# Forward and reverse scans in one stream of 32 chunks, and the scan's output projection in one stage with the input stage of the attention that follows

**Trace summary.** How to read it: one execution, slowest core, us unless ns; L and a number is a source line. 1 busy time by engine, 2 the same in 40 slices (tenths; PEclk the granted TensorE clock), 3 DMA queues, 4 the chain that set the end, 5 groups by cost and what they waited for, 6 DMA issues and landing times. The chain is left out here.

```text
span 8599.0 us, 133275 instructions
## 1 busy us (share of the span) xinstructions
PE 7649.1 (89%) x38899; PEld 3079.3 (36%) x38900; DVE 7351.8 (85%) x10758; ACT 5097.1 (59%) x7698; POOL 3712.1 (43%) x1828
## 2 busy tenths in 40 slices
PE   6999999989898888888888888888779999999899
PEld 3333333335543333333333333333443333333355
DVE  6988888958868999999979999999458988988588
ACT  3577777762256666666656555555224777777622
POOL 0010111000018999999969999999300010011000
PEclk8899999989999999999999999999987999999899
DMA  6101111012262222222233333333561011011122
GB/s 174 17 20 19 19 21 25 13 45 75 67 234 85 83 82 83 83 83 82 82 100 101 101 99 101 101 97 100 166 196 29 20 19 20 19 19 19 37 72 65
DMA packets 542812, 617.68 MB, mean 72 GB/s; under 512 B 195969, under 2 KB 353921, under 8 KB 538081
## 3 DMA queue, kind: packets, MB, share of 16 engines
q1 hardware_dynamic: 537568, 576.35, 22.8%
q0 software_dynamic: 4608, 33.56, 1.9%
HBM read 411.41 MB, written 163.76 MB: 67 GB/s over the span
## 5 line engine op out<-in xcount | busy, mean ns | idle before, releaser
L833 DVE TENSOR_REDUCE ffn_att_mx<-psum 128x1 f32<-128x512 f32 (+3 forms) x4608 | 2725.7, 653 | 354.9 <-PE psum L674 199.4
L794 ACT ACTIVATE ffn_att_e<-psum,unscale 128x1024 f32<-128x1024 f32 (+3 forms) x2560 | 2378.7, 985 | 750.0 <-PE psum L739 744.0
L641 POOL TENSOR_SCALAR_AFFINE_SELECT ffn_att_e<-ffn_att_e 128x512 f32<-128x512 f32 x512 | 326.1, 637 | 3007.8 <-ACT ffn_att_e L794 3007.8
L674 PE MATMUL psum<-ffn_att_k,ffn_att_q 48*128 48x512 f16 (+3 forms) x5120 | 1433.5, 366 | 173.5 <-DMA ffn_att_v<-v 58.1
L1697 POOL TENSOR_TENSOR scan_r_h<-scan_r_h,scan_r_cs 128x1024 f32<-128x1024 f32 x512 | 1207.7, 2451 | 148.2 <-ACT scan_r_state L1860 144.7
L1697 POOL TENSOR_TENSOR scan_f_h<-scan_f_h,scan_f_cs 128x1024 f32<-128x1024 f32 x512 | 1204.7, 2446 | 117.0 <-ACT scan_f_state L1860 114.8
L705 PE MATMUL psum<-ffn_att_e,ffn_att_v 128*32 128x512 f32 (+3 forms) x10240 | 1234.2, 555 | 8.0 <-ACT ffn_att_o L809 2.6
L1776 PE MATMUL psum<-scan_f_h,ident 128*128 128x512 f32 x2048 | 1002.5, 630 | 83.9 <-POOL scan_f_h L1697 83.4
L1776 PE MATMUL psum<-scan_r_h,ident 128*128 128x512 f32 x2048 | 980.6, 620 | 75.3 <-POOL scan_r_h L1697 74.5
L1900 ACT ACTIVATE psum<-scan_r_dt,scan_r_an 128x512 f32<-128x512 f32 x1024 | 698.0, 682 | 460.2 <-DVE scan_r_h L1992 460.0
L674 PEld LDWEIGHTS psum<-ffn_att_k,ffn_att_q 48*128 48x128 f16 x5120 | 394.5, 94 | 1554.0 <-DVE ffn_att_mx L833 1268.3
(11 more groups left out here) (261 smaller groups left out, 9895.2 us busy)
## 6 DMA issues: line engine op xcount, KB each, us to landing
scan_f_cs<-scan_f_bcd SPq DMA_DIRECT2D x264, 256.0 KB, 3.1
scan_r_cs<-scan_r_bcd SPq DMA_DIRECT2D x264, 256.0 KB, 3.2
scan_f_bs<-scan_f_bcd SPq DMA_DIRECT2D x82, 256.0 KB, 3.4
scan_r_bs<-scan_r_bcd SPq DMA_DIRECT2D x82, 256.0 KB, 3.4
scan_f_win<-xp SPq DMA_DIRECT2D x18, 1036.0 KB, 6.7
scan_r_win<-xp SPq DMA_DIRECT2D x18, 1036.0 KB, 7.0
mamba_out_ys<-yz SPq DMA_DIRECT2D x18, 1024.0 KB, 7.3
scan_r_yi<-y SPq DMA_DIRECT2D x17, 1024.0 KB, 9.3
```

The costliest lines, as they stand in the source:

```text
L674: ins = nc.tensor.matmul(psum[:, turn, j * w:(j + 1) * w], q[at, i // HALF, pair, i % HALF * P:(i % HALF + 1) * P], k[at, c * P:c * P + w] ...
L794: nc.scalar.activation(E[:, s % PB, 2 * hp:2 * hp + 2, off:CH], psum[:, 2 * hp:2 * hp + 2, off:CH], ACT.Exp, scale=unscale[:, 0:1]).then_i ...
L833: nc.vector.reduce_max(mx[:, hh * 2 + pairs[0]:hh * 2 + pairs[1], i // HALF, i % HALF, c // TT], psum[:, turn, 0:(pairs[1] - pairs[0]) * w ...
```

**Timings so far.**

| what | value |
|---|---|
| median of 3 runs | 8606.55 us |
| profiled execution: its own time, and its span | 8600.78 us, 8599.0 us |
| mean granted TensorE clock | 0.951 |
| busy over the span: PE, DVE, ACT, POOL | 89%, 85%, 59%, 43% |
| forward scan phase: first to last scan on DVE | 2611.33 to 4302.74 us |
| reverse scan phase: first to last scan on DVE | 4375.99 to 6101.67 us |
| `mamba_out`: PE matmuls, busy | 512, 121.5 us |
| `mamba_out`: first to last addition on DVE | 6134.01 to 6275.73 us |
| diagonals of the reverse convolution, 16 products on DVE | 8.33 us |
| 6150 to 6200 us (`mamba_out`): granted clock, DMA share, GB/s | 0.98, 0.78, 226 |
| 6300 to 6350 us (`ffn_in`): granted clock, DMA share, GB/s | 0.94, 0.63, 190 |

**Reference program.**

```python
def mamba_branch(xz, ...):                       # D_INNER 512, D_STATE 16
    x, z = split(xz)
    x = silu(causal_conv4(x, conv_w) + conv_b)
    dt, Bm, Cm = split(x_proj_w @ x)
    dt = softplus(dt_w @ dt + dt_b);  A = -exp(A_log)
    h_t = exp(dt_t * A) * h_{t-1} + (dt_t * x_t) * B_t      # for each of 512 x 16 states
    return (sum_n h_t * C_t + D * x) * silu(z)

def mamba(x):
    xz = in_proj_w @ layernorm_affine(x)
    y_f = mamba_branch(xz, weights_f)
    y_r = mamba_branch(xz[..., ::-1], weights_r)[..., ::-1]
    return x + out_proj_w @ (y_f + y_r)

def attention_input(x):                          # the start of ffn
    n = rmsnorm(layernorm(x)) * attn_norm_w
    return wq @ n, wk @ n, wv @ n

x = x + 0.5 * ffn(layernorm(x))
x = x + mamba(layernorm(x))
x = x + 0.5 * ffn(layernorm(x))
```

**Patch.** The two calls of `mamba_scan` become one phase `mamba_scans` with 32 chunks, 16 forward and then 16 reverse. The weights of both directions are loaded and prepared at its start. Eight chunks around the turn (12 to 19) are written out, the others run in loops; a chunk before the turn prepares inputs with the reverse weights where they are for chunk 16 or later. In the reverse half the addition of the forward y moves from state 1 to state 9 of the chunk, and the load of the next y from state 5 to state 11.

`mamba_out` and the second `ffn_in` become one phase. The sum `x2` stays in SBUF as the input of the statistics and is also stored for the last residual; the load of it is gone. PE runs the output projection of chunk i+2 between the q projection of chunk i and the turn of chunk i+1. The output weights are the first load of the phase, and the load of chunk i+4 is issued when chunk i+2 has been added. The first `ffn_in` is as it was.

```diff
-def mamba_scan(nc, tag, psum, ident, reverse, xp, zs, y_other, y_out, conv_w, conv_b, xprojT, dtT, dt_b, a_log, d_w, B, S):
+def mamba_scans(nc, tag, psum, ident, xp, zs, y, yz, weights, B, S):
...
-        if reverse:
-            yi = sb("yi", [P, DM, CH])
-        cw, cb, tb, dw = sb("cw", [P, DM, TAPS]), sb("cb", [P, DM]), sb("tb", [P, DM]), sb("dw", [P, DM])
-        cwd = sb("cwd", [P, DM, TAPS, P])
-        dwd = sb("dwd", [P, DM, P])
-        al, an = sb("al", [P, DM, DS]), sb("an", [P, DM, DS])
-        wx = sb("wx", [P, DM, BC + DTR])
-        wt = sb("wt", [BC + DTR, DI])
+        yi = sb("yi", [P, DM, CH])
+        cw, cb, tb, dw = ([sb(f"{n}{d}", [P, DM, TAPS] if n == "cw" else [P, DM]) for d in "fr"] for n in ("cw", "cb", "tb", "dw"))
+        cwd = [sb(f"cwd{d}", [P, DM, TAPS, P]) for d in "fr"]
+        dwd = [sb(f"dwd{d}", [P, DM, P]) for d in "fr"]
+        an = [sb(f"an{d}", [P, DM, DS]) for d in "fr"]
+        wx = [sb(f"wx{d}", [P, DM, BC + DTR]) for d in "fr"]
+        wt = [sb(f"wt{d}", [BC + DTR, DI]) for d in "fr"]
...
-            for r in range(NC):
-                step(r, r % 2, r == 0, r == 0, r == NC - 1)
-            if B > 1:
-                with eng.Fori(0, B - 1) as b:
-                    for r in range(NC):
-                        step(b * NC + NC + r, r % 2, False, r == 0, r == NC - 1)
+            def alone(i):
+                step(i, i % 2, i == 0, i % NC == 0, i % NC == NC - 1, lambda k: i + k >= N)
+            def batches(first, count, rev):
+                if count > 0:
+                    with eng.Fori(0, count) as b:
+                        for r in range(NC):
+                            step(b * NC + first + r, r % 2, False, r == 0, r == NC - 1, lambda k: rev)
+            for i in range(NC):
+                alone(i)
+            batches(NC, B - 2, False)
+            for i in range(max(N - NC, NC), N + NC):
+                alone(i)
+            batches(N + NC, B - 1, True)
...
+                sp.dma_start(cw[0][:, :, :], weights[0][0]).then_inc(cw_in, 16)
+                load(0, False)
+                for d in range(2):
+                    _, conv_b, xprojT, dtT, dt_b, a_log, d_w = weights[d]
+                    for dst, src in ((cb[d][:, :], conv_b), (tb[d][:, :], dt_b), (dw[d][:, :], d_w), (an[d][:, :, :], a_log),
+                                     (wx[d][:, :, :], xprojT.rearrange("(m p) n -> p m n", p=P)), (wt[d][BC:BC + DTR, :], dtT)):
+                        sp.dma_start(dst, src).then_inc(w_in[d], 16)
+                sp.dma_start(cw[1][:, :, :], weights[1][0]).then_inc(w_in[1], 16)
...
                         if n == 3 and not first:
-                            store(i - 1)
-                        if n == 5 and reverse:
-                            if not first:
-                                hold(sp, stored, 16 * i, sp_passed)
-                            sp.dma_start(yo[:, :, :], cols(zs, place(i))).then_inc(z_in, 16)
-                            hold(sp, y_added, DM * (i + 1), sp_passed)
-                            sp.dma_start(yi[:, :, :], cols(y_other, place(i + 1))).then_inc(y_in, 16)
+                            store(i - 1, way(-1))
+                        if n == 5 and way(0):
+                            hold(sp, stored, 16 * i, sp_passed)
+                            sp.dma_start(yo[:, :, :], cols(zs, place(i, True))).then_inc(z_in, 16)
+                            if not way(-1):
+                                sp.dma_start(yi[:, :, :], cols(y, place(i, True))).then_inc(y_in, 16)
+                        if n == SP_Y and way(0):
+                            hold(sp, y_added, DM * (i - N + 1), sp_passed)
+                            sp.dma_start(yi[:, :, :], cols(y, place(i + 1, True))).then_inc(y_in, 16)
...
-                            nc.tensor.matmul(psum[:, m, :], ident[:, :], yi[:, m, :], start=False, stop=False).then_inc(y_added, 1)
+                        nc.tensor.matmul(psum[:, m, :], dwd[rev][:, m, :], u[par][:, m, :], start=True, stop=False)
+                def add_other(i):
+                    pe.wait_ge(y_in, 16 * (i - N + 1))
+                    for m in range(DM):
+                        nc.tensor.matmul(psum[:, m, :], ident[:, :], yi[:, m, :], start=False, stop=False).then_inc(y_added, 1)
...
+                        if n == PE_Y and way(0):
+                            add_other(i)
...
+                act.wait_ge(w_in[1], 112)
+                nc.scalar.activation(an[1][:, :, :], an[1][:, :, :], ACT.Exp).then_inc(a_exp, 1)
+                act.wait_ge(a_neg, 2)
...
+                dve.wait_ge(w_in[1], 112)
+                diagonals(1)
+                skips(1)
...
+                negate(1)
...
+def mamba_out_ffn_in(nc, tag, psum, ident, spread, y_in, base, outT, x_out, t_out, qp, kp, v_out, w_norm, wqT, wkT, wvT, B, S):
...
+                sp.dma_start(wo[:, :, :], outT.rearrange("(m p) n -> p m n", p=P)).then_inc(wo_in, 16)
+                load(0, 0)
+                load(1, 1)
...
+                    if more:
+                        sp.wait_ge(joined, 2 * (i + 3))
+                        store_x(i + 2, par)
+                        load((i + 4) % n_chunks, par)
...
+                def join(i, par):
+                    dve.wait_ge(loaded[par], 32 * (i // 2 + 1))
+                    dve.wait_ge(x_stored[par], 16 * (i // 2))
+                    for n in range(2):
+                        dve.wait_ge(o_ps, 2 * i + n + 1)
+                        nc.vector.tensor_tensor(xs[par][:, 2 * n:2 * n + 2, :], psum[:, 6 + n, :].rearrange("p (t c) -> p t c", t=2),
+                                                bs[par][:, 2 * n:2 * n + 2, :], ALU.add).then_inc(joined, 1)
...
+                join(0, 0)
+                statistics(0, 0)
+                norm(0, 0)
+                join(1, 1)
+                statistics(1, 1)
+                def step(i, par, nxt, more):
+                    if nxt:
+                        norm(i + 1, 1 - par)
+                    split_low_q(i, par)
+                    if more:
+                        join(i + 2, par)
+                        statistics(i + 2, par)
+                    split_low_k(i, par)
+                phase_steps(dve, step)
...
+                def out_project(i, par):
                     pe.wait_ge(loaded[par], 32 * (i // 2 + 1))
-                    pe.wait_ge(added, 2 * i)
+                    pe.wait_ge(joined, 2 * i)
                     for t in range(TT):
                         for m in range(DM):
-                            ins = nc.tensor.matmul(psum[:, 2 * par + t // 2, (t % 2) * C:(t % 2 + 1) * C],
+                            ins = nc.tensor.matmul(psum[:, 6 + t // 2, (t % 2) * C:(t % 2 + 1) * C],
                                                    ys[par][:, m, t * P:(t + 1) * P], wo[:, m, :], start=m == 0, stop=m == DM - 1)
                         if t % 2:
                             ins.then_inc(o_ps, 1)
...
+                out_project(0, 0)
+                out_project(1, 1)
+                turn(0)
+                pe.wait_ge(w_in, 64)
+                def step(i, par, nxt, more):
+                    pe.wait_ge(aT_sb, CK * (i + 1))
+                    pe.wait_ge(low, 2 * i)
+                    for m in range(CK):
+                        for k in range(CK):
+                            ins = nc.tensor.matmul(psum[:, 2 + m, :], wq[:, k, m * P:(m + 1) * P], aT[par][:, k, :],
+                                                   start=k == 0, stop=k == CK - 1)
+                    ins.then_inc(q_ps, 1)
+                    if more:
+                        out_project(i + 2, par)
+                    if nxt:
+                        turn(i + 1)
+                    for k in range(CK):
+                        ins = nc.tensor.matmul(psum[0:KW, 4, :], wk[:, k, :], aT[par][:, k, :],
+                                               start=k == 0, stop=k == CK - 1)
+                    ins.then_inc(k_ps, 1)
+                    pe.wait_ge(v_ready, i)
+                    for t in range(TT):
+                        for k in range(CK):
+                            ins = nc.tensor.matmul(psum[:, 5, t * KW:(t + 1) * KW], aT[par][:, k, t * P:(t + 1) * P],
+                                                   wv[:, k, :], start=k == 0, stop=k == CK - 1)
+                    ins.then_inc(v_ps, 1)
                 phase_steps(pe, step)
...
+                def step(i, par, nxt, more):
+                    act.wait_ge(q_ps, i + 1)
+                    act.wait_ge(stored[par], STORES * (i // 2))
+                    nc.scalar.activation(q2[par][:, 0, :, :], psum[:, 2:4, :], ACT.Copy, scale=spread[:, 0:1]).then_inc(high, 1)
+                    if nxt:
+                        weigh(i + 1, 1 - par)
+                    act.wait_ge(k_ps, i + 1)
+                    nc.scalar.activation(k2[par][:, 0, :], psum[0:KW, 4, :], ACT.Copy, scale=spread[0:KW, 1:2]).then_inc(high, 1)
+                    act.wait_ge(v_ps, i + 1)
```

(104 more changed lines are left out.)

278 lines of the change are left out of this document (168 added, 110 removed).

**Estimate beforehand.** The prediction took the scans as bound by DVE and the joined phase by PE, their savings adding up across a barrier: 8606.5 - 73 (turn) - 50 (joined phase) - 2 (clock, drains) gives about 8482 us, range 8462 to 8504 us.

**Effect.** The kernel now needs 1.6% less time.

The changed kernel takes 8467.99 us (median of 4 runs, 8462.55 to 8473.06), against 8605.13 us for the kernel before in the same comparison: a ratio of 0.9838 with a 95% interval of 0.9826 to 0.985, so 137 us less. The profiled execution took 8473.06 us, the longest of the four; its span is 8471.3 us, the mean granted clock 0.954 (0.951 before).

The account below looks back on a forecast made before the run.

Parts of the forecast that it names:

- The turn: Between last forward and first reverse scan: all 73 us of drain, barrier, weights and reverse prologue counted as removed.
- The second set of weights: Scan prologue: the second set of diagonals, 8.33 us, falls into DVE's wait, 21.45 us in the reverse phase, costing nothing.
- The scans: Scan chunks: bound by DVE, almost without a gap inside a direction; the later addition of y leaves each engine's work unchanged.
- The prediction's strongest risk: Reverse scans: moving the addition of y costs each of 16 chunks 8 us of DVE waiting, 128 us; slower had chance 0.01.
- The joined stage: First output projection to end of ffn_in: bound by PE, 257 us in place of 304 us, saving about 50 us.
- 8.15 us of attention input: Joined phase on PE: 16 steps of 8.15 us, which with 14 projections make 231 us.
- 7.17 us of projection: Joined phase on PE: 14 projections of 7.17 us, which with 16 steps make 231 us.
- DVE's low parts of k: Joined phase: some 6 us of waits, by estimate, because these now stand behind the addition and the statistics.
- The start: First output projection: starts perhaps 3 us sooner, because its weights are loaded first.
- The load waits: In mamba_out: the chunk-by-chunk load waits go, as part of the saving of about 50 us.
- a better clock and smaller drains: Whole kernel: a further 2 us taken off the time.

**Why the prediction was right in its time, and which of its terms were off.**

**The main cause.** The change makes the kernel 137 us faster (8605.13 to 8467.99 us), because it removes waits and keeps the matmuls and scans. By the traces about 77 us of it lie in the scan phases: 71.0 us between the last forward and the first reverse scan, 7.5 us within the forward scans, 0.8 us within the reverse ones, less 1.8 us of a longer start. About 64 us lie where the output projection met the input stage of attention. With only the scans joined, the scans took 77.4 us less from their first memset to their last scan. With only the output stage joined, the kernel was 63 us faster. In the trace of the full change the stretches that it touches sum to 141.4 us less.

**The turn.** The prediction counted all 73 us between the last forward and the first reverse scan, since a chunk prepares its successor on the side. That held but for 2 us: 73.25 us became 2.23 us, and the 2.29 us product in them belongs to any seam between chunks.

**The second set of weights.** It was forecast to be free, its diagonals priced at 8.33 us and hidden in DVE's wait of 21.45 us. The diagonals are (4.1 us with the skip weights, and 17.47 us of the wait remain). But ScalarE now makes the exponential of the reverse decay rates late in the prologue, DVE waits 5.24 us for it before negating them, and the first scan comes 1.8 us later after the start of the phase. This small term was missing.

**The scans.** The prediction took the 16 forward chunks as unchanged. They became 7.5 us shorter (1691.4 to 1683.9 us). To cross the turn the change writes chunks 12 to 15 out, as both kernels do with chunks 0 to 3, and a written-out chunk takes about 104.85 us where one in a loop takes 105.7 us, and 108.7 us where the loop turns back. The kernel before with just these four chunks written out, and nothing joined, had a forward half of 1686.0 us, so 5.5 of the 7.5 us are shown to come from that. The reverse half kept its length (1725.7 and 1724.9 us), so moving the addition of y cost nothing. The prediction's strongest risk, 8 us of waiting in each reverse chunk and about 8612 us in all (by its own sum 8482 + 128 = 8610), did not come about.

**The joined stage.** Its limit was named rightly: PE, the sum of both stages' matmuls. PE is busy for 182.00 of 182 us from 6100 to 6282 us, at a granted clock of 1.00. The size was off. The prediction made it 257 us, and it took 246.6 us. The terms that failed are those of a joined step: 8.15 us of attention input and 7.17 us of projection, plus 6 us in all for DVE's low parts of k. DVE finishes them in time and PE never waits in steady state, so the 6 us were not there. The 7.17 us are the length of a projection that stands alone. Between other matmuls the next row starts 6.9 us after its start, and a joined step takes 15.08 us, not 15.32, which is 3.4 us over 14 steps. The last step took 7.4 us and not 8.15, since it turns no further chunk. The start came 5.6 us sooner where 3 had been estimated.

**Where the 57.5 us of the joined stage come from.** Before, PE needed 146.4 us for the 16 projections. Waits were 24.9 us of it: 2.5 to 2.8 us for a load in every second chunk and 0.8 to 0.9 us in the others. At 7.17 us each the projections would take 114.7 us, and the remaining 6.7 us are four that took 8.83 to 8.86 us. Another 21.5 us was the one wait of PE for the first normed tokens, behind the barrier and the reload of x2, and the first matmuls after it were 4.0 us longer than later ones of their kind. That is 57.1 us. Of the same kinds the joined stage keeps 3.1 us (a wait of 0.88 us and a first projection of 9.37 us), and its shorter steps give 3.4 us, which makes 57.4.

**The load waits.** They were a matter of late issue: with four load buffers, a second result buffer and nothing joined, the DMA engines moved 282 GB/s in place of 202 to 234, the chunk fell from about 9.3 to 7.96 us, and the trace shows 23 us less for the stage with its start. The join needs no such rate. It spreads 3.25 MiB (3.41 MB) over 15.1 us of matmuls, at 226 GB/s by the window from 6100 to 6282 us.

**The clock.** The slow rows in this account are those at a lower granted clock. 1.00 is the upper of TensorE's two levels, 2.4 GHz, and the lower one is 1.2 GHz. The four projections of 8.83 to 8.86 us had a mean of 0.81. One was the first, after 20.14 us without a matmul, and three came after load waits of 2.54 to 2.65 us. Four others came after load waits of 2.48 to 2.84 us and took 7.17 us at 1.00, so the length of the wait alone does not tell which. After the wait of 21.47 us the clock was 0.53, and the first transposes and q matmuls took 1.94 and 6.77 us in place of 1.04 and 3.65. The joined stage keeps PE busy and has one slow row, its first, at 0.76. So about 8.5 of the 57.5 us are clock. The prediction's steps of 7.17 and 8.15 us are rows at 1.00, so its saving on this stage already held most of that. The further 2 us that it took off for a better clock and smaller drains had no row behind them, and no run shows them as a term of their own.

**What the sum left out, and luck.** Most of the misses fell to the same side: the forward scans, the joined stage and its start gained about 20 us more than forecast, the turn and the prologue 4 us less, and the measured time lies 6 us above the low end of the range. All phases that the change doesn't edit were taken as fixed. Between the traces of different kernels they vary more than the margin of such a sum: the stretch up to the first memset of the scans took 2548.6 to 2561.5 us, and attention with `ffn_out` took 2129.2 to 2145.4 us where nothing stalled. With only the scans joined they were not fixed at all: VectorE waited 46.3 us in the last `ffn_out` without a releaser in the profile, and the kernel was 48 us faster in place of about 77. The same kernel with VectorE's later instructions shifted by 64 has no such waits and took 8514.9 us. That the full change places that loop well is luck: nothing in the prediction considered it.

**What to carry to other kernels.**

A seam between two phases costs the drain, the barrier and the prologue of the next. If the inner loop already prepares its successor on the side, running both as one stream wins nearly that whole gap, here 71.0 of 73.25 us, and its length can be read off the timeline before the edit. The two stages here, which left PE idle at different moments, added up to the sum of their matmuls when joined, so take the matmul time per chunk inside a run of matmuls and not from one that stands alone, and look for rows that a lower granted clock made longer. When a kernel with loops gains less than its edited phases show, compare the untouched phases too, and look for waits on "issue" beside packets of an instruction queue.

**What the runs showed of the hardware.**

A loop's cost depends on where it lies in the engine's stream of instructions. DVE's loop in the last `ffn_out` did not stall in the kernel before, in the changed one, with the output stage joined alone, with the deeper loads or with four chunks written out. With the stream of scans alone it had about five packets of 8192 bytes in each turn (61.5 us) and waited 7.3 to 8.1 us each of the six times that it turned back. Shifting it by 128 or 256 instructions left that as it was, and shifting it by 64 removed it (8514.9 us, against 8566 us with the other shifts). This fits a buffer that holds four such blocks: a loop that lies over four stays in it, one that lies over five is fetched anew at every turn. The number four is inferred from the five packets and not measured. During the first 4 us of one such wait (8132 to 8140 us) the DMA engines moved mostly 320 to 390 GB/s of data; whether the fetch is slower for that was not tried.

The Trainium skill, page "Runtime: NRT & Kernel Launch", section "Instruction fetch mechanics", says that a taken branch whose target is outside the window held on chip forces a fetch before execution goes on, and the waits here agree. It gives the refill of most engines as blocks of 16 KiB, or 256 instructions, with 32 KiB held. The instruction length of 64 bytes, by which 8192 bytes are 128 instructions, is an estimate worked out from that pair. The queue seen here moved 8192 bytes at a time and a shift by half of 128 instructions was enough, so on the block size the measurement decides.

The scans pay less where their loops turn back: at each such turn one product on DVE waits 1.3 to 1.7 us for nothing that the profile names, and the forward chunk there is 3.0 us longer before the change (108.7 against 105.7 us) and 1.6 us after it (107.3 against 105.65). Apart from that a chunk in the loop takes 0.8 us more than a written-out one. Fetching is not shown to be the reason: in the changed kernel the instruction queue moved four packets of 8192 bytes in a chunk of either kind (3580 to 3686 us in the loop, 4003 to 4108 us written out).
